# Layer 1 of a two-layer spectral convolution: the array S built once in compact form and copied into place by twelve DMAs

## The chip, the cores and the metric

The kernel runs on the 8 cores of one Trainium2 chip (two dies of four cores); each core computes one sample of the batch of 8. The metric is device microseconds of the slowest core, median of three runs.

## The reference, cut to what matters

```python
def _L1_conv_ref(x, conv, skip_kernel, skip_bias):     # x here: the group-normalised input (N, 256, 256, 64)
    w = conv[0] + 1j * conv[1]
    x_ft = jnp.fft.rfftn(x, axes=(-3, -2))
    x_ft_trunc = x_ft[..., :MODES, :MODES, :]          # 16 x 16 modes
    out_trunc = jnp.einsum('bxyi,xyio->bxyo', x_ft_trunc, w)
    ...
    spectral = jnp.fft.irfftn(out_ft, s=spatial, axes=(-3, -2))
    skip = x @ skip_kernel + skip_bias
    return spectral + skip
x = x + _L0_conv_ref(_gn(x), ...)                      # layer 0, same structure, then silu
x = x + _L1_conv_ref(_gn(x), ...)                      # layer 1, the one that the change touches
```

The inverse transform has two steps. From the mixed modes (called rows, 31 real numbers per channel and column mode) a first product with the table D gives S: for each of 256 columns w and each of 64 channels, 31 numbers. A second product with the table G turns the 31 numbers into the 256 image rows. The skip term and the input itself are one 64x64 product on the layer's input.

## The kernel before

The program has five parts that follow one another: `first_pass` (forward transform and statistics of the input), `mixing(0)`, `layer0_pass`, `mixing(1)` and `layer1_pass`. Only the last is touched. It writes the 16.8 MB result of a core in 16 units of 1 MB (`UNITS`), each of 4 steps (`UC`), so 64 steps `t`.

Accuracy is kept with fp16 pairs: S is stored in `S16` as 93 rows (`K3 = 3 * KR`, `KR` = 31), the high part of S, the low part, and the high part again, against the table `G16` with its own high, high, low rows. The three row groups of S come out of TensorE together: the fp16 rows `Q16` hold three copies side by side (made by two DVE copies, L545 and L546), so that a product of L565 fills 93 PSUM rows. `s_high` (ScalarE, L573) rounds the 93 rows to fp16 with the middle 31 masked to zero, `s_split` (DVE, L580) subtracts that and writes S16. S has 32 such pieces: 8 (`S_EARLY`) ahead of the loop, 24 inside it, at the steps of `S_AT`. `S_NEEDED` makes TensorE wait for the 8, 16 or 32 finished pieces at steps 0, 16 and 32.

A step of the loop does: 8 products of S16 with a quarter of G16 into a PSUM bank (L1233); every fourth step the 32 products of the skip term of the unit (L1214, on four row groups, input tile turned by the DVE transposes of L593); possibly a piece of S. Six PSUM banks (`BR`) hold sums and two (`Sp`) hold pieces of S. ScalarE brings the banks out to SBUF (L1258); DVE does one of four in the second half (`by_dve`, L1289). Three buffers `done` (`OU`) take the finished units. On the queue of SyncE `store(u)` (L1197) writes a finished unit to HBM, and one `load` (L1190) brings back the 2 MB of the layer's input that have no room in SBUF. The bringing out of unit u waits in `put_out` until the store of unit u - 3 has landed, because it reuses that buffer:

```python
eng.wait_ge(z_ready, g + 1)
wait_past(eng, stored[u % OU], 16 * (u // OU))
```

Transfers of SyncE go out in the order in which its program has them, all on one queue (q1). Every semaphore of a transfer counts to 16. Elsewhere in the program `load_skip` (L365) brings in the skip weights (two transfers of 64 rows) and the bias (one transfer of a single row); it is called once per layer.

Of the kernel before, what the change touches and what calls it, by code (L numbers as in the profile page):

```python
# [137 lines left out]
def program(nc, x, xt, W0, b0, fw, conv, W1, b1, tab_d, tab_f32, tab_g, tab_join0, tab_join1, tab_r, out):  # L138
# [4 lines left out]
    with ctx:  # L143
# [413 lines left out]
        def s_before(n):  # L557

            return n - 3 if n < S_EARLY else max(n - 1, S_EARLY)
# [575 lines left out]
        def layer1_pass():  # L1135
            KR = 31
            K3 = 3 * KR
            with ExitStack() as c:  # L1138
# [3 lines left out]
                def sem(name):  # L1142
                    return c.enter_context(nc.semaphore(f"{name}_2"))

                def banks(name, count):
                    return [c.enter_context(nc.psum_tensor(f"{name}{j}_2", [P, CH], F32)) for j in range(count)]
# [7 lines left out]
                Rp, Sp = banks("Rp", BR), banks("Sp", 2)  # L1154
                loaded = [sem(f"x1_loaded{s}") for s in range(SLOTS)]
                stored = [sem(f"out_stored{s}") for s in range(OU)]
                high, low, third, q_ready = sem("rows_high"), sem("rows_low"), sem("third_rows"), sem("rows_ready")
                s_ready, sh_ready, s_done = sem("s_ready"), sem("s_high_ready"), sem("s_done")
                z_ready, out_act, out_dve = sem("sum_ready"), sem("out_by_act"), sem("out_by_dve")
                STEPS = range(-S_EARLY, NCH + LAG)  # L1160
                UC = NCH // UNITS


                def by_dve(g):
# [10 lines left out]
                def put_out(eng, g):  # L1175

                    u, quadrant = g // UC, g % UC
                    eng.wait_ge(z_ready, g + 1)
                    wait_past(eng, stored[u % OU], 16 * (u // OU))
                    to = done[u % OU].rearrange("p (w b q h) -> p q (w b) h", w=8, b=HB, q=4)[:, quadrant]  # L1180
                    return to, Rp[g % BR][:, :].rearrange("p (n h) -> p n h", h=32)
                block = c.enter_context(nc.Block())

                @block.sync
                def _(sp):
# [19 lines left out]
                @block.tensor  # L1205
                def _(pe):
                    def skip_product(u, k):

                        for quadrant in range(4):
                            rows = slice(32 * quadrant, 32 * quadrant + 32)  # L1210
                            xv = tiles[rows, SLOT1[u // HB]].rearrange("p b (n w two k h) -> p n two k w b h",
                                                                       n=2, w=8, two=2, k=2)[:, u % HB]
                            for odd in range(2):
                                last = nc.tensor.matmul(  # L1214
                                    Rp[(UC * u + quadrant) % BR][C * odd:C * odd + C, :].rearrange("p (w b h) -> p w b h", w=8, b=HB),
                                    Wq[rows, k, :], xv[:, odd, k], start=u == 0 and k == 0, stop=u > 0 and k == 1)
                            if u and k == 1:
                                last.then_inc(z_ready, 1)
                    for t in STEPS:
                        if t == -S_EARLY:  # L1220
                            pe.wait_ge(turned_tiles, UC)
                            skip_product(0, 0)
                        if t == 4 - S_EARLY:
                            skip_product(0, 1)
                        if 0 <= t < NCH:
                            st, half, quadrant = t // SCH, t // UC % HB, t % UC
                            if t in S_NEEDED:
                                pe.wait_ge(s_done, S_NEEDED[t])
                            if t >= BR:
                                wait_out(pe, t - BR)  # L1230
                            for wp in range(8):
                                w0 = (MW * COLUMNS1[st] + 16 * half + 2 * wp) % (W // 2)
                                last = nc.tensor.matmul(Rp[t % BR][:, C * wp:C * wp + C].rearrange("p (b h) -> p b h", b=HB),  # L1233
                                                        S16[0:K3, t // HC, w0:w0 + 2, :].rearrange("p w c -> p (w c)"),
                                                        G16[0:K3, :].rearrange("p (b q h) -> p b q h", b=HB, q=4)[:, :, quadrant],
                                                        start=t >= UC and wp == 0, stop=t < UC and wp == 7)
                            if t < UC:
                                last.then_inc(z_ready, 1)
                            elif quadrant == 3:
                                pe.wait_ge(turned_tiles, t + 1)  # L1240
                                skip_product(t // UC, 0)
                                skip_product(t // UC, 1)
                        if t in S_AT:
                            n = S_AT[t]
                            if n < S_EARLY:
                                pe.wait_ge(q_ready, n * QG // S_EARLY + 1)

                            wait_past(pe, s_done, s_before(n))
                            s_product(s_bank(Sp, Rp[4:], n), Q16, n, S_OPS[n][0]).then_inc(s_ready, 1)

                @block.scalar
                def _(act):
                    rows_by_act(range(HIGH_BEFORE), Qf, Q16, high, third)
                    for t in STEPS:
                        g = t - LAG
                        if 0 <= g < NCH and not by_dve(g):
                            to, bank = put_out(act, g)
                            nc.scalar.activation(to, bank, ACT.Copy, scale=itau[:, 0:1]).then_inc(out_act, 1)  # L1258
                        if t in S_AT:
                            n = S_AT[t]  # L1260
                            act.wait_ge(s_ready, n + 1)

                            wait_past(act, s_done, n - 2 + 1)
                            s_high(s_bank(Sp, Rp[4:], n), K3, 1, Sh, n).then_inc(sh_ready, 1)
                            if n == 1:
                                rows_by_act(range(HIGH_BEFORE, QG), Qf, Q16, high, third)

                @block.gpsimd
                def _(pool):
                    rows_by_pool(pool, Q16, high, third)  # L1270

                @block.vector
                def _(v):
                    for t in STEPS:
                        rows_by_dve(v, t, Qf, Q16, high, low, third, q_ready)
                        if t - 1 in S_AT:
                            n = S_AT[t - 1]
                            v.wait_ge(sh_ready, n + 1)
                            s_split(s_bank(Sp, Rp[4:], n), K3, Sh, S16, n).then_inc(s_done, 1)
                        j = t + TURNED_EARLY  # L1280
                        if TURNED_EARLY <= j < NCH:
                            st = j // SCH
                            if j % SCH == 0 and st >= SLOTS:
                                v.wait_ge(loaded[SLOT1[st]], 16)
                            turn_tile(j).then_inc(turned_tiles, 1)
                        g = t - LAG
                        if 0 <= g < NCH and by_dve(g):
                            to, bank = put_out(v, g)
                            nc.vector.tensor_scalar(to, bank, itau[:, 0:1], None, ALU.mult).then_inc(out_dve, 1)  # L1289


        tiles = keep("tiles", [P, SLOTS, HB, MW * C])
# [68 lines left out]
```

## Time and profile before

| | before |
|---|---|
| median of 3 runs | 362.25 us (361.67 to 363.35) |
| the profiled execution | 362.26 us; span of its slowest core 360.5 us |
| the other cores | 353.9 to 359.6 us |
| mean granted TensorE clock, by core | 0.879 to 0.899 |
| PE busy | 280.0 us (78%) |
| DVE busy | 238.2 us (66%) |
| ACT busy | 179.3 us (50%) |
| moved by DMA | 87.56 MB, mean 243 GB/s |

The span runs from the first to the last instruction of a core. The last pass begins at 268.7 us of it. PE is TensorE's matmuls, PEld its weight loads, DVE the vector engine, ACT ScalarE, POOL GpSimd, SP the queue of SyncE. [...]

### The profile page before, as it was taken

Reading aid. Unit: us, or ns where it says so; the run is one execution under the profiler, and the core shown is the slowest. Engines: PE = TensorE matmul, PEld = TensorE weight load, DVE = VectorE, ACT = ScalarE, POOL = GpSimd, SP = SyncE. Lnnn points to the kernel's source line nnn. Section 1 sums busy time; section 2 is a strip of 40 time slices with the busy share of each in tenths; the row PEclk is TensorE's granted clock in tenths of the full one; section 3 lists DMA queues with packets and bytes.
Section 4 is the critical chain, followed back from the end, with each engine's and each line's share of the span. In section 5 each row is a group of like instructions: output and inputs, shape, how many; then the busy total and the mean of one; then the engine's idle time right before and its main releaser. Section 6 shows DMA issues by size and latency. Waiting matters only on the chain. (4 is left out here: it accounts for less than half of the span.)

```text
span 360.5 us, 7572 instructions; the slowest of 8 cores (353.9 to 360.5 us)
## 1 busy us (share of the span) xinstructions
PE 280.0 (78%) x2932; PEld 176.3 (49%) x2932; DVE 238.2 (66%) x790; ACT 179.3 (50%) x315; POOL 88.8 (25%) x92
## 2 busy tenths in 40 slices
PE   0559945973974699999999999787958888779992
PEld 0112511441432499886877878345425644444541
DVE  0078759937501581387795899795949857877961
ACT  1012411343311966787865645633457567874552
POOL 0000000004000018876878888900201000000000
PEclk9998998796989759999999999956896598978998
DMA  7997999999899964696977894770700088435877
GB/s 201 306 330 249 282 333 333 349 342 335 292 310 326 333 279 155 194 290 240 285 252 235 249 264 135 241 217 4 242 3 0 2 252 333 204 151 232 337 312 291
DMA packets 14232, 87.56 MB, mean 243 GB/s; under 512 B 1812, under 2 KB 2420, under 8 KB 6772
## 3 DMA queue, kind: packets, MB, share of 16 engines
q1 hardware_dynamic: 14196, 87.08, 72.7%
q8 instruction: 23, 0.38, 0.5%
q14 instruction: 13, 0.11, 0.1%
HBM read 68.20 MB, written 18.87 MB: 242 GB/s over the span
## 5 line engine op out<-in xcount | busy, mean ns | idle before, releaser
L1106 POOL TENSOR_TENSOR tiles<-tiles,act_out 128x512 f32<-128x512 f32 x64 | 80.3, 1272 | 25.0 <-ACT act_out L1070 24.5
L997 PE MATMUL Rp<-Wskip,xts 128*128 128x128 f32 x512 | 71.6, 285 | 4.0 <-PEq L601 2.8
L997 PEld LDWEIGHTS Rp<-Wskip,xts 128*128 128x128 f32 x512 | 68.8, 199 | 8.7 <-issue 3.9
L225 DVE BATCH_NORM_STATS2 bst<-tiles 128x6 f32<-128x64 f32 (+1 forms) x352 | 57.3, 240 | 8.1 <-POOL tiles L1106 8.0
L225 DVE BATCH_NORM_STATS2 rows<-tiles 128x6 f32<-128x256 f32 x128 | 42.2, 408 | 27.0 <-DMA tiles<-in_x 26.9
L580 DVE TENSOR_TENSOR S<-Sp,Sh 99x512 f16<-99x512 f32 (+1 forms) x56 | 37.5, 673 | 29.6 <-ACT Sh L573 29.6
L178 PE MATMUL Yp<-tiles,tab 128*64 128x512 f32 x128 | 35.3, 702 | 27.4 <-DMA tiles<-in_x 14.3
L1070 ACT ACTIVATE act_out<-Rp,itau 128x512 f32<-128x512 f32 x64 | 43.7, 684 | 19.5 <-PE Rp L1009 18.5
L573 ACT ACTIVATE Sh<-Sp,tab 99x512 f16<-99x512 f32 (+1 forms) x56 | 38.2, 685 | 21.4 <-PE Sp L565 17.2
L593 DVE STREAM_TRANSPOSE tiles<-tiles 128x512 f32<-128x512 f32 x64 | 41.6, 682 | 0.0
L1214 PE MATMUL Rp<-tiles,Wskip 32*64 32x512 f32 x512 | 38.6, 716 | 1.9 <-PEq L601 1.9
L465 ACT ACTIVATE xts<-Yp 128x512 f32<-128x512 f32 x16 | 9.6, 597 | 51.9 <-PE Yp L178 51.9
L178 PEld LDWEIGHTS Yp<-tiles,tab 128*64 128x64 f32 x128 | 9.9, 160 | 51.1 <-DMA tiles<-in_x 19.8
L565 PE MATMUL Sp<-D,rows 96*99 96x64 f16 (+3 forms) x320 | 27.8, 229 | 6.2 <-DVE S L580 5.0
L565 PEld LDWEIGHTS Sp<-D,rows 96*99 96x99 f16 (+1 forms) x320 | 23.7, 142 | 16.6 <-DVE S L580 7.8
L1258 ACT ACTIVATE xts<-Rp,itau 128x512 f32<-128x512 f32 x38 | 24.4, 684 | 11.5 <-PE Rp L1214 10.1
L1233 PE MATMUL Rp<-G,S 93*128 93x64 f16 x512 | 24.4, 201 | 5.7 <-ACT xts L1258 3.1
L772 ACT ACTIVATE rows<-Ob_m 128x512 bf16<-128x512 f32 x16 | 10.1, 630 | 34.3 <-DVE Ob_m L649 34.3
L1233 PEld LDWEIGHTS Rp<-G,S 93*128 93x128 f16 x512 | 20.1, 103 | 14.4 <-issue 7.0
L649 DVE TENSOR_TENSOR Ob_m<-Op_m,tab 128x512 f32<-128x512 f32 x16 | 10.9, 682 | 22.0 <-PE Op_m L838 21.9
L1009 PE MATMUL Rp<-S,G 99*128 99x512 f16 x64 | 24.6, 387 | 0.1
L676 POOL TENSOR_TENSOR rows<-Xall,rs_m 128x128 f32<-128x128 f32 x4 | 1.7, 420 | 85.9 <-DVE rs_m L696 85.9
(162 smaller groups left out, 285.6 us busy)
## 6 DMA issues: line engine op xcount, KB each, us to landing
tiles<-in_x SPq DMA_DIRECT2D x11, 2048.0 KB, 19.2
xts<-in_xt SPq DMA_DIRECT2D x32, 512.0 KB, 5.4
out<-xts SPq DMA_DIRECT2D x11, 1024.0 KB, 4.9
tiles<-in_fw SPq DMA_DIRECT2D x4, 2048.0 KB, 18.7
more_weights_ahead<-in_fw SPq DMA_DIRECT2D x3, 2048.0 KB, 34.1
S<-in_conv SPq DMA_DIRECT2D x6, 1024.0 KB, 8.6
out<-rows SPq DMA_DIRECT2D x5, 1024.0 KB, 4.9
xts<-in_fw SPq DMA_DIRECT2D x1, 2048.0 KB, 13.7
```

Source lines behind the costliest of these rows:

```text
L178: last = nc.tensor.matmul(bank[rows * t:rows * t + rows, :], Fh[:, hb, 0:rows], tile[:, hb].rearrange("p (w c) -> p w c", c=C)[:, wide * j ...
L225: return nc.vector.bn_stats(bst[:, st, g, :], tiles.rearrange("p t b (w c) -> p (t b w) c", c=C)[:, :, 2 * g:2 * g + 2])
L565: last = nc.tensor.matmul(bank[0:K3, width * u:width * u + width], Q16[:, o0 + u].rearrange("p a k -> p (a k)"), D16[:, P * half + w0:P * ...
L573: return nc.scalar.activation(Sh[0:K3, n % 2, :].rearrange("p (w o) -> p w o", o=o), bank[0:K3, :].rearrange("p (o w) -> p w o", o=o), ACT ...
L580: return nc.vector.tensor_tensor(S16[0:K3, half, w0:w0 + width, o0:o0 + o], bank[0:K3, :].rearrange("p (o w) -> p w o", o=o), Sh[0:K3, n % ...
L593: return nc.vector.transpose(block, block)
L997: last = nc.tensor.matmul(Rp[ch % BR][:, P * i:P * i + P], xts[:, u % XT, P * wp:P * wp + P], Wskip[:, :], start=i == 0, stop=False)
L1009: nc.tensor.matmul(Rp[t % BR][:, :], G16[0:K3, P * hb:P * hb + P], S16[0:K3, t // HC, w0:w0 + 8, :].rearrange("p w c -> p (w c)"), start=F ...
L1070: nc.scalar.activation(act_out[:, ch % AO, :], Rp[ch % BR][:, :], ACT.Silu, scale=itau[:, 0:1])\
L1106: nc.gpsimd.tensor_tensor(chunk(ch), chunk(ch), act_out[:, ch % AO, :], ALU.add).then_inc(x1_ready, 1)
L1214: last = nc.tensor.matmul(Rp[(UC * u + quadrant) % BR][C * odd:C * odd + C, :].rearrange("p (w b h) -> p w b h", w=8, b=HB), Wq[rows, k, : ...
L1233: last = nc.tensor.matmul(Rp[t % BR][:, C * wp:C * wp + C].rearrange("p (b h) -> p b h", b=HB), S16[0:K3, t // HC, w0:w0 + 2, :].rearrange ...
```

## The change

Rows are now kept once, 32 wide (`Q16`, the last one zero), not three times. The products of S with D go to four column groups of TensorE: group j (32 PSUM rows, 31 of them real) makes the 64 columns w of quarter j for 8 channels. Eight such pieces of 32 products each hold all of S. ScalarE writes their fp16 high part to `High`, DVE the low part to `Low`, both 128 rows x 64 columns x 64 channels. Twelve DMAs on SyncE's queue copy them into S16: for each of the four quarters `j` the high part twice and the low part once, each 31 rows of 8 KB (254 KB). They stand in SyncE's program ahead of the first store.

The loop then has no work on S. `sums(u)` waits for the three copies of its quarter (`s_in`), order of quarters 0, 1, 3, 2: quarter 0 serves units 0 to 3, quarter 1 units 4 to 7, quarters 3 and 2 alternate by two units from unit 8 on, and quarter 2 is first used by unit 10. All eight PSUM banks hold sums, so two units are under way; the skip products of unit u wait until unit u - 2 is brought out. DVE brings out one bank of four in every unit, two in the last two.

```diff
-                BR, OU, LAG = 6, 3, 4
+                BR, JW = 8, W // 4
                 S16 = sb("S16", [P, 2, W // 2, C], F16)
-                Sh = sb("Sh", [P, 2, CH], F16)
-                Q16, Qf = rows16(KR), rows32(KR)
+                High, Low = sb("High", [P, JW, C], F16), sb("Low", [P, JW, C], F16)
+                Qf = rows32(KR)
+                Q16 = rows_room[0:96, 0:C * R2].rearrange("p (c k) -> p c k", c=C)
...
                 def by_dve(g):
-                    return g // UC >= UNITS // 2 and g % UC == 1 or g == NCH - 1
+                    return g % UC == 1 or g % UC == 3 and g // UC >= UNITS - 2
...
+                def s_of(n):
+
+                    own = slice(8 * n, 8 * n + 8)
+                    return High[:, :, own], Low[:, :, own], Rp[4 + n % 4][:, :].rearrange("p (o w) -> p w o", o=8)
...
+                    sp.wait_ge(s_high, 8)
+                    for j in J_ORDER:
+                        for term, part in ((0, High), (2, High), (1, Low)):
+                            if term == 1:
+                                sp.wait_ge(s_low, 8)
+                            sp.dma_start(S16[KR * term:KR * term + KR, j // 2, JW * (j % 2):JW * (j % 2) + JW, :],
+                                         part[32 * j:32 * j + KR]).then_inc(s_in[j], 16)
...
+                    def sums(u):
+
+                        pe.wait_ge(s_in[COLUMNS1[u // HB] // 2], 48)
...
+                    for n in range(8):
+                        if n % 2 == 0:
+                            pe.wait_ge(low, n // 2 + 1)
+                            pe.wait_ge(third, n // 2 + 1)
+                        wait_past(pe, s_low, n - 3)
+                        for i in range(8):
+                            for j in range(4):
+                                last = nc.tensor.matmul(Rp[4 + n % 4][32 * j:32 * j + R2, JW * i:JW * i + JW], Q16[:, 8 * n + i],
+                                                        D16[:, JW * j:JW * j + JW], start=True, stop=True)
+                        last.then_inc(s_ready, 1)
+                    skip_product(0, 1)
+                    for u in range(1, UNITS):
+                        pe.wait_ge(turned_tiles, UC * (u + 1))
+                        if u == 1:
+                            pe.wait_ge(s_low, 8)
+                        else:
+                            for quadrant in range(4):
+                                wait_out(pe, UC * (u - 2) + quadrant)
+                        skip_product(u, 0)
+                        skip_product(u, 1)
+                        if u == 1:
+                            sums(0)
+                        sums(u)
...
+                    for g in range(QG):
+                        split(slice(0, R2), g).then_inc(high, 1)
...
+                    for n in range(8):
+                        s_by_act(n)
...
+                    for n in range(8):
+                        v.wait_ge(s_high, n + 1)
+                        there, to, bank = s_of(n)
+                        nc.vector.tensor_tensor(to, bank, there, ALU.subtract).then_inc(s_low, 1)
+                    for j in range(TURNED_EARLY, 2 * UC):
+                        turn(j)
```

TensorE from the first sums of the last pass on, before (L1233 are the sums, L1214 the skip products, L565 the pieces of S):

```order
L1233 MATMUL Rp_2<-G,S_2 128x64 x40
L565 MATMUL Sp_2<-D,rows 93x64 x8
L1233 MATMUL Rp_2<-G,S_2 128x64 x8
L565 MATMUL Sp_2<-D,rows 93x64 x8
L1233 MATMUL Rp_2<-G,S_2 128x64 x8
L565 MATMUL Sp_2<-D,rows 93x64 x8
L1233 MATMUL Rp_2<-G,S_2 128x64 x8
L1214 MATMUL Rp_2<-tiles,Wskip 64x512 x16
```

and now the same engine from the start of the last pass (L1253 are the pieces of S, L1229 the skip products, L1239 the sums):

```order
L1229 MATMUL Rp_2<-tiles,Wskip 64x512 x8
L1253 MATMUL Rp_2<-D,rows 32x64 x256
L1229 MATMUL Rp_2<-tiles,Wskip 64x512 x24
L1239 MATMUL Rp_2<-G,S_2 128x64 x64
L1229 MATMUL Rp_2<-tiles,Wskip 64x512 x16
L1239 MATMUL Rp_2<-G,S_2 128x64 x32
```

All products of S now stand in one row ahead of the first sums, and the last two rows repeat to the end, once for each unit. (The listing counts a product of fp32 operands once, where the trace has two.)

The queue of SyncE in the last pass, before:

```order
L1197 DMA out<-xts 128x2048 [waits out_by_act_2]
L1190 DMA tiles<-x_dram 128x2x2048 [waits sum_ready_2]
L1197 DMA out<-xts 128x2048 [waits out_by_act_2]
L1197 DMA out<-rows 128x2048 [waits out_by_act_2]
```

and now:

```order
L1211 DMA S_2<-High 31x4096 [waits s_high_2]
L1211 DMA S_2<-High 31x4096
L1211 DMA S_2<-Low 31x4096 [waits s_low_2]
L1211 DMA S_2<-High 31x4096 x2
L1211 DMA S_2<-Low 31x4096 [waits s_low_2]
L1211 DMA S_2<-High 31x4096 x2
L1211 DMA S_2<-Low 31x4096 [waits s_low_2]
L1211 DMA S_2<-High 31x4096 x2
L1211 DMA S_2<-Low 31x4096 [waits s_low_2]
L1205 DMA out<-xts 128x2048 [waits out_by_act_2,out_by_dve_2]
L1198 DMA tiles<-x_dram 128x2x2048 [waits sum_ready_2]
L1205 DMA out<-xts 128x2048 [waits out_by_act_2,out_by_dve_2]
```

Twelve transfers of 31 rows now stand ahead of the first store and of the load; the rest keeps its order.

## Rows read from the trace of the kernel before

**Rows 1.** The page: clock, DMA share and rate in 40 slices, packets, queue.
```profile
PEclk9998998796989759999999999956896598978998
DMA  7997999999899964696977894770700088435877
...
DMA packets 14232, 87.56 MB, mean 243 GB/s; under 512 B 1812, under 2 KB 2420, under 8 KB 6772
...
q1 hardware_dynamic: 14196, 87.08, 72.7%
```
**Rows 2.** Timeline of the last pass: start us, us, engine line op.
```profile
268.76 3.71 ACT L527 ACTIVATE rows<-rows,tau 32x496 f16<-32x496 f32 x5 [1.01 <-PEq L601]
...
269.51 0.72 DVE L549 SCALAR_TENSOR_TENSOR rows<-rows,tau 32x496 f16<-32x496 f32 x1 [1.27 <-ACT rows L527]
...
272.37 1.49 PE L565 MATMUL Rp<-D,rows 96*93 96x64 f16 x16 [0.59 <-DVE rows L546]
...
280.90 2.32 PE L1233 MATMUL Rp<-G,S 93*128 93x64 f16 x40 [2.08 <-DVE S L580]
...
286.56 3.31 PE L1214 MATMUL Rp<-tiles,Wskip 32*64 32x512 f32 x32
...
328.99 1.97 PE L1214 MATMUL Rp<-tiles,Wskip 32*64 32x512 f32 x32
...
334.32 0.75 DVE L1289 TENSOR_SCALAR xts<-Rp,itau 128x512 f32<-128x512 f32 x1
```
**Rows 3.** The chain that ended last, in the loop's first half.
```profile
293.57 0.24 PE Rp L1233 x8
...
295.71 0.49 PE Sp L565 x8
...
296.22 0.69 ACT Sh L573
...
296.93 0.69 DVE S L580
297.62 0.62 DVE tiles L593
298.24 0.59 DVE S L580
```
**Rows 4.** The same chain in the second half: one unit.
```profile
331.71 0.64 PE Rp L1233 x16
332.36 1.89 PE Rp L1214 x30
...
334.26 0.69 ACT xts L1258
...
335.01 0.64 PE Rp L1233 x16
```
**Rows 5.** Stretches: busy us of PE, PEld, DVE, ACT, POOL; clock; DMA share, GB/s.
```profile
281.00:287.00 6.00, 6.00 (x96) 5.64 (x104) 5.23 (x9) 3.79 (x7) 0.00 (x0) 0.50 0.01 3
...
333.30:336.60 3.30, 3.12 (x80) 1.64 (x72) 3.16 (x6) 1.84 (x3) 0.00 (x0) 1.00 0.78 323
...
334.00:336.00 2.00, 1.82 (x48) 1.28 (x48) 1.86 (x4) 1.74 (x3) 0.00 (x0) 1.00 1.01 418
```
**Rows 6.** Issues on DMA queues: times, KB each, median us to landing.
```profile
out<-xts SPq DMA_DIRECT2D x11, 1024.0 KB, 4.9
...
Wd<-in_W SPq DMA_DIRECT2D x4, 16.0 KB
...
bd<-in_b SPq DMA_DIRECT2D x2, 0.2 KB
rows<-in_tab_join SPq DMA_DIRECT2D x1, 32.0 KB, 1.7
```
**Rows 7.** The DMA view of 268 to 361 us, the last pass alone.
```profile
DMA packets 2588, 19.06 MB, mean 205 GB/s; under 512 B 272, under 2 KB 272, under 8 KB 272
...
q1 hardware_dynamic: 2576, 18.88, 52.1%
```

More of the change, by code:

```diff
@@ L1181, in put_out, with sixteenth @@
                     return to, Rp[g % BR][:, :].rearrange("p (n h) -> p n h", h=32)
+                def s_of(n):
+                    own = slice(8 * n, 8 * n + 8)
+                    return High[:, :, own], Low[:, :, own], Rp[4 + n % 4][:, :].rearrange("p (o w) -> p w o", o=8)
+                def sixteenth(rows, g):
+                    return rows[:, 16 * g:16 * g + 16, 0:KR]
                 block = c.enter_context(nc.Block())
@@ L1213, in skip_product @@
                             for odd in range(2):
-                                last = nc.tensor.matmul(
+                                nc.tensor.matmul(
                                     Rp[(UC * u + quadrant) % BR][C * odd:C * odd + C, :].rearrange("p (w b h) -> p w b h", w=8, b=HB),
-                                    Wq[rows, k, :], xv[:, odd, k], start=u == 0 and k == 0, stop=u > 0 and k == 1)
-                            if u and k == 1:
-                                last.then_inc(z_ready, 1)
@@ L1219, in _ @@
[L1219 to L1230, printed above, removed]
+                                    Wq[rows, k, :], xv[:, odd, k], start=k == 0, stop=False)
@@ L1231, in _ @@
+                    def sums(u):
+                        pe.wait_ge(s_in[COLUMNS1[u // HB] // 2], 48)
+                        for quadrant in range(UC):
                             for wp in range(8):
-                                w0 = (MW * COLUMNS1[st] + 16 * half + 2 * wp) % (W // 2)
-                                last = nc.tensor.matmul(Rp[t % BR][:, C * wp:C * wp + C].rearrange("p (b h) -> p b h", b=HB),
-                                                        S16[0:K3, t // HC, w0:w0 + 2, :].rearrange("p w c -> p (w c)"),
+                                w0 = MW * COLUMNS1[u // HB] + 16 * (u % HB) + 2 * wp
+                                last = nc.tensor.matmul(Rp[(UC * u + quadrant) % BR][:, C * wp:C * wp + C].rearrange("p (b h) -> p b h", b=HB),
+                                                        S16[0:K3, w0 // (W // 2), w0 % (W // 2):w0 % (W // 2) + 2, :].rearrange("p w c -> p (w c)"),
@@ L1235, in _ @@
                                                         G16[0:K3, :].rearrange("p (b q h) -> p b q h", b=HB, q=4)[:, :, quadrant],
[L1236 to L1249, printed above, removed]
+                                                        start=False, stop=wp == 7)
+                            last.then_inc(z_ready, 1)
@@ new lines, in _ @@
+                    pe.wait_ge(turned_tiles, UC)
+                    skip_product(0, 0)
+                    for n in range(8):
[8 more added lines that the diff above has]
+                        last.then_inc(s_ready, 1)
@@ L1251, in _, with split @@
                 @block.scalar
                 def _(act):
[L1253 to L1266, printed above, removed]
+                    def split(rows, g):
+                        return nc.scalar.activation(sixteenth(Q16[rows], g), sixteen(Qf, g), ACT.Copy, scale=tau[0:R2, 0:1])
@@ new lines, in s_by_act @@
+                    def s_by_act(n):
+                        act.wait_ge(s_ready, n + 1)
+                        to, _, bank = s_of(n)
+                        nc.scalar.activation(to, bank, ACT.Copy).then_inc(s_high, 1)
+                    for g in range(QG):
+                        split(slice(0, R2), g).then_inc(high, 1)
+                        if g < THIRD_BY_ACT:
+                            split(slice(2 * R2, 3 * R2), g).then_inc(third, 1)
+                    for n in range(8):
+                        s_by_act(n)
@@ L1268, in _ @@
+                    for g in range(NCH):
+                        if not by_dve(g):
+                            nc.scalar.activation(*put_out(act, g), ACT.Copy, scale=itau[:, 0:1]).then_inc(out_act, 1)
                 @block.gpsimd
                 def _(pool):
-                    rows_by_pool(pool, Q16, high, third)
+                    for g in range(THIRD_BY_ACT, QG):
+                        pool.wait_ge(high, g + 1)
+                        pool.wait_ge(third, g)
+                        nc.gpsimd.tensor_copy(sixteenth(Q16[2 * R2:], g), sixteenth(Q16[0:R2], g)).then_inc(third, 1)
@@ L1272, in _, with turn @@
                 @block.vector
                 def _(v):
[L1274 to L1289, printed above, removed]
+                    def turn(j):
+                        st = j // SCH
+                        if j % SCH == 0 and st >= SLOTS:
+                            v.wait_ge(loaded[SLOT1[st]], 16)
+                        turn_tile(j).then_inc(turned_tiles, 1)
@@ new lines, in _ @@
+                    nc.vector.memset(Q16[:, :, KR], 0.0)
+                    for g in range(QG):
+                        v.wait_ge(high, g + 1)
+                        nc.vector.scalar_tensor_tensor(out=sixteenth(Q16[R2:2 * R2], g), in0=sixteen(Qf, g), scalar=tau[0:R2, 0:1],
+                                                       in1=sixteenth(Q16[0:R2], g), op0=ALU.mult, op1=ALU.subtract).then_inc(low, 1)
+                    for n in range(8):
+                        v.wait_ge(s_high, n + 1)
+                        there, to, bank = s_of(n)
+                        nc.vector.tensor_tensor(to, bank, there, ALU.subtract).then_inc(s_low, 1)
@@ new lines, in _ @@
+                    for j in range(TURNED_EARLY, 2 * UC):
+                        turn(j)
+                    for u in range(UNITS):
+                        for j in range(UC * (u + 2), min(UC * (u + 3), NCH)):
+                            turn(j)
+                        for g in range(UC * u, UC * u + UC):
+                            if by_dve(g):
+                                to, bank = put_out(v, g)
+                                nc.vector.tensor_scalar(to, bank, itau[:, 0:1], None, ALU.mult).then_inc(out_dve, 1)
```

12 lines of the change are left out of this document (6 added, 6 removed).

## The prediction

> **What bounds the kernel now.** The change touches only the last pass, so I first looked on the page where that pass lies in the 40 slices: from slice 30 on the granted clock falls to 0.5 and 0.6 for a while and the DMA share is near zero for three slices [rows 1]. Nothing is written to HBM while the first quarter of S is made. Then I read the timeline from 268.7 us. The pass begins at 268.76 with ScalarE's six roundings of the rows, the first sums start at 280.90, and that wait is for the last early piece of S [rows 2]: 12.1 us of opening.
>
> Then I read the chain of waits in the loop. In the first half it goes round from a product of S to ScalarE's rounding, to DVE's subtraction, through a transpose to the next subtraction, and back to TensorE [rows 3]: the work on S sets the pace. The skip products of unit 1 start at 286.56, those of unit 8 at 328.99: seven units in 42.4 us, 6.1 us each [rows 2]. In the second half, with S finished, a unit takes 335.01 - 331.71 = 3.30 us: 0.64 sums, 1.89 skip products, 0.69 ScalarE and some issue, and again 0.64 sums of which most lies beside ScalarE [rows 4]. PE is busy 3.12 of 3.30 us there, DVE 3.16, DMA share 0.78 at 323 GB/s [rows 5]. So a loop without S runs at about 3.2 us a unit, and this is all that the change can bring: eight units at 6.1 to 3.2 us.
>
> Last the DMA rows. In a stretch where all engines are full, 418 GB/s at a share of 1.01 is 418 / (16 x 1.01) = 25.9 GB/s for each of the 16 engines [rows 5]; over the whole span it is 87.08 MB / (0.727 x 360.5 us x 16) = 20.8 GB/s [rows 1]. These are the two ends for what one engine moves.
>
> **How many engines a transfer uses** decides this case. A transfer closes with one packet of 4 bytes on each engine that it ran on. In the last pass 17 transfers (16 stores, one load) leave 272 packets under 512 B, which is 17 x 16, beside 16 x 128 + 256 of data, 2576 in all [rows 7]. Over the whole execution the 19 groups of issues sum to 91 transfers. Their small data packets are 4 x 64 of the skip weights, 2 of the bias and 128 of the last join table [rows 6], 386 together; 1812 - 386 = 1426 closing packets [rows 1], and 1426 = 89 x 16 + 2 x 1. So the 89 transfers of 128, 96 or 64 rows ran on 16 engines and the two of a single row on one each: a transfer is dealt out by its rows. All row counts that got 16 engines divide by 16, into equal shares. The new copies have 31 rows, and 31 cannot be dealt into equal shares on any number of engines except one. No row shows an uneven deal, so I take one engine for each of the twelve. The bounds are one engine (31 packets of 8 KB one after the other) and sixteen (two packets at most on any).
> [...] No run here shows 31 rows yet.
>
> **The change, part by part.**
> *Rows and copies of rows.* Six roundings on ScalarE and four subtractions of 0.72 us on DVE stay; the eight DVE copies (L545, L546), two of which stood ahead of each pair of products, go. The first product of S can start when the first subtraction ends, 269.51 + 0.72, so at about 270.3 [rows 2].
> *Products of S.* Before: 16 products in 1.49 us at half clock, 93 ns each [rows 2]. Now 256 of 32 columns of weights and 64 of data. The sums' products (128 and 64) take 0.64 us for 16 at full clock, 40 ns [rows 4], as little as 0.24 us for 8, 30 ns [rows 3], and 2.32 us for 40 at half clock, 58 ns [rows 2]. At 30 ns all 256 take 7.7 us, at 58 ns 14.8; with a quarter of the sums' weights, but mostly at half clock, I take 40 ns, 10.2 us. ScalarE and DVE need 8 x 0.69 each and follow one piece behind. S is complete at 270.3 + 10.2 + 0.05 + 0.69 + 0.69 = 282.0 us (279.4 to 286.6).
> *The twelve copies.* 31 x 8192 B = 254 KB each; on one engine at 25.9 GB/s 9.8 us, at 20.8 GB/s 12.2 us. Twelve follow each other on the same engine: 118 us (147 us at the slow rate). I take 25.9, the rate of the stores in this very pass, since nothing else runs beside the copies. A store takes 4.9 us to land [rows 6] with 64 KB per engine, 2.5 us of data, so 2.4 us are fixed, half of it ahead of the data. The copies end at 282.0 + 1.2 + 118 = 401.3 us. Quarter 0 is there at 314, quarter 1 at 343.
> *What waits for them.* TensorE makes unit 0 to 2 after 314, and they are brought out. Their three stores and the 2 MB load are issued, but the copies stand ahead of them on the queue, so on that one engine their share waits until 401.3. Unit 3 reuses the buffer of unit 0, so its bringing out waits for that store; units 3 and 4 fill the eight banks and TensorE stops. This is the stall that I expect to see, some 80 us.
> *After 401.3.* On that engine: store 0 (8 packets, 2.5 us) lands at 405.0, the load (16 packets) ends at 408.9, stores 1 and 2 land at 412.7 and 415.2. Unit 3 is out at 405.0 + 1.84 = 406.9 (three banks of ScalarE [rows 5]), unit 4 at 414.6. TensorE, which stood still, begins at half clock as it did at 281 to 287 [rows 5]: unit 5 takes 3.31 + 32 x 0.058 = 5.2 us [rows 2] and is done at 412.1, unit 6 runs from 414.6 to 419.8, unit 7, part of it at full clock, to 424.3. Eight units more at 32 x 0.040 + 1.89 = 3.17 us end at 449.7. Here the loop without S works at the pace that it was made for. The last banks are out at 450.5 and the last store lands 4.9 us later: 455.4 us.
> *Cover.* The transposes of DVE (4 x 0.62 a unit [rows 3]) and its 0.75 us [rows 2], 3.2 in all, stay beside TensorE's 3.17; with the copies gone they would be next in line, a few tenths in all. The bringing out by ScalarE, 1.84 a unit, has room.
>
> **The sum.** Span 360.5 -> 455.4 us; outside the span lie 362.26 - 360.5 = 1.76 us, which gives **457 us**. The profiled execution (362.26) equals the median of the runs (362.25), so no correction is due. Ends of this case: S early and a warm TensorE after the stall take 2.6 + 4 us off, 450; copies at 20.8 GB/s and S late add 28.4 + 4.6, 490.
>
> **Rivals.**
> *Spread copies, faster.* If the 31 rows are dealt over sixteen engines, a copy costs two packets, 0.64 us, and all twelve 7.7 us: they end near 291 and quarter 0 is there at 286, hidden behind the skip products of unit 1 (transposes 6 and 7 until 283.3, then 3.31 us at half clock: 286.6). The two first units' sums take 64 x 0.058 = 3.7 us: 290.3. Fourteen units of 3.17 us end at 334.7, the last store lands at 340.4, the time is 342 us. DMA isn't the bound: 7.7 + 16 x 2.5 + 5.1 us of data in 57 us. Everything in rows 3 to 5 speaks for this saving; what speaks against it is the count of closing packets alone. It decides from the point where a copy costs under about 3.5 us: the stores then begin no later than now. Range 338 to 352.
> *One engine, but stores not held behind the copies.* If the shares of the stores overtake, only the sums wait. Unit 10 needs quarter 2, there at 402.5; it and units 11 to 15 take 1.9 + 15.9 + 2 us for the clock, plus 0.8 and 4.9: span 428, time 430 us. The stores and copies share one queue, which speaks against it.
> *The copies are slow also when spread* (sixteen engines, but TensorE kept at half clock by waits on DMA, 5.2 us a unit in place of 3.17): 16 x 2 us on 342 is 374. The loop held full clock at a PE share of 3.12 in 3.30 [rows 5], so I give it next to nothing.
>
> **How the numbers follow.** One engine with the stores behind: 0.80, since every transfer that the trace has fits the rule of equal shares. One engine, overtaking stores: 0.05. Spread: 0.15, of which 0.01 is lost to the clock or comes out level. A measurement of this kernel tells about 0.5% from no change. Faster 0.14, same 0.01, slower 0.85. Range 430 to 490: it takes the ends of the first case (450 to 490) and reaches down to the overtaking one; the faster case (338 to 352) is left out, as no more than 2 in 10 lie there and beyond.
>
> **What would show it.** In the profile of the changed kernel: copies that land 10 us apart and reach 120 us for the last; a DMA share of about 1/16 between 283 and 400; closing packets that count 1 and not 16 for each copy; TensorE idle from before 330 to about 400, with SP's stores landing 80 us after issue; then 3.2 us a unit. The forecast is wrong if the first three copies have landed by 290. If they land at 314 but the first store does so long before 400, the queue's order is what I had wrong.

## The result

| | before | after |
|---|---|---|
| median | 362.17 us (361.67 to 363.35) | 456.88 us (454.95 to 458.36) |
| the profiled execution | 362.26 us, span 360.5 | 454.95 us, span 452.9 |
| ratio after / before | | 1.2551, interval 1.2488 to 1.2615 |

The change makes the kernel 94.7 us slower. The forecast was 457 us, in a range of 430 to 490. (Both kernels have four runs here, so the median before differs a little from the 362.25 given above.)

The page of the profile after. The digits answer to [rows 1], those of PEclk in tenths of full speed:

```profile
PEclk9999889688859999999998897655955555557997
DMA  8979999999965795777555410000000006616887
GB/s 210 325 263 282 334 341 336 339 328 332 342 228 162 213 273 208 263 259 257 183 174 202 131 66 5 25 26 28 27 26 26 27 26 220 262 48 253 334 329 289
DMA packets 14615, 90.61 MB, mean 200 GB/s; under 512 B 1824, under 2 KB 2432, under 8 KB 6784
```

From slice 25 to slice 32 (counted from 0), some 90 us, the core moves 25 to 28 GB/s at a DMA share of 0.06 (345 to 365 us, below): one engine of sixteen at work. The bytes that it moves in slices 33 and 34 are shares of the first stores and of the load on the other engines. Packets under 512 B went from 1812 to 1824, so the twelve copies left twelve closing packets, one each. In the trace the closing packets are records of 4 bytes: SyncE's queue has 1426 of them before and 1438 after. In time, the same on the queue of SyncE (the second number is how long the queue's entry took):

```profile
281.22 1.33 SPq L1211 DMA_DIRECT2D S<-High  x2
...
309.90 18.88 SPq L1211 DMA_DIRECT2D S<-High  x2
328.82 9.42 SPq L1211 DMA_DIRECT2D S<-Low  x1
...
357.42 9.62 SPq L1211 DMA_DIRECT2D S<-Low  x1
367.22 9.44 SPq L1205 DMA_DIRECT2D out<-xts  x1
376.71 2.81 SPq L1198 DMA_DIRECT2D tiles<-x_dram  x1
```

After the first few an entry takes 9.42 us or more, about as long as the engine takes for one copy. Quarters 0 and 1 arrive at 312.81 and 341.79 us (below), three copies or 28.98 us apart, so a copy takes 9.66 us, and 253,952 B in 9.66 us is 26.3 GB/s. TensorE and ScalarE in the same time, with the idle time ahead of each row in brackets:

```profile
312.81 3.60 PE L1239 MATMUL Rp<-G,S 93*128 93x64 f16 x64 [25.90 <-DMA S<-Low]
...
341.79 1.89 PE L1239 MATMUL Rp<-G,S 93*128 93x64 f16 x32 [16.82 <-DMA S<-Low]
406.30 3.72 PE L1229 MATMUL Rp<-tiles,Wskip 32*64 32x512 f32 x32 [62.62 <-DVE tiles L593]
409.95 1.19 PE L1239 MATMUL Rp<-G,S 93*128 93x64 f16 x32
413.69 3.58 PE L1229 MATMUL Rp<-tiles,Wskip 32*64 32x512 f32 x32 [2.55 <-DVE tiles L593]
```
```profile
319.47 1.85 ACT L1287 ACTIVATE rows<-Rp,itau 128x512 f32<-128x512 f32 x3 [2.16 <-PE Rp L1239]
404.31 1.84 ACT L1287 ACTIVATE xts<-Rp,itau 128x512 f32<-128x512 f32 x3 [82.99 <-DMA out<-xts]
```

Quarter 0 is there at 312.8, quarter 1 at 341.8. TensorE stands still twice: 16.8 us until quarter 1 is there, and 62.6 us behind unit 4. ScalarE waits 83 us for the first store, brings unit 3 out at 404.31 to 406.15, and TensorE goes on at 406.30. The view puts TensorE's wait down to a transpose of DVE; but the product starts 0.15 us after ScalarE's last bank, and the program has it wait for that bank too: ScalarE, held by the store, is the one. A name in brackets is the last one by the profile, and here the row of ScalarE corrects it.

Once the jam is gone the loop runs as it was made to (stretches, columns as in [rows 5]):

```profile
345.00:365.00 20.00, 0.00 (x0) 0.00 (x0) 0.00 (x0) 0.00 (x0) 0.00 (x0) 0.50 0.06 26
418.00:443.00 25.00, 25.00 (x547) 13.39 (x551) 23.24 (x38) 15.67 (x26) 0.00 (x0) 1.00 0.84 341
```

### The profile page after: what moved, and what is told of

It reads as the page before. It is cut to its first block and busy times, and to the rows that moved or that the text cites. A ratio compares the mean times of both kernels' runs of the same rounds, so it can differ in the third digit from the quotient of the medians.

```text
span 452.9 us, 7650 instructions; the slowest of 8 cores (445.4 to 452.9 us)
## 1 busy us (share of the span) xinstructions
PE 266.6 (59%) x2996; PEld 166.0 (37%) x2996; DVE 227.4 (50%) x768; ACT 159.6 (35%) x282; POOL 89.0 (20%) x92
## 2 busy tenths in 40 slices
DMA packets 14615, 90.61 MB, mean 200 GB/s; under 512 B 1824, under 2 KB 2432, under 8 KB 6784
## 5 line engine op out<-in xcount | busy, mean ns | idle before, releaser
L1229 PE MATMUL Rp<-tiles,Wskip 32*64 32x512 f32 x512 | 38.6, 714 | 67.8 <-DVE tiles L593 65.9
L997 PEld LDWEIGHTS Rp<-Wskip,xts 128*128 128x128 f32 x512 | 70.3, 202 | 9.4 <-issue 5.6
L1320 DVE TENSOR_SCALAR xts<-Rp,itau 128x512 f32<-128x512 f32 x12 | 8.6, 727 | 115.7 <-DMA out<-xts 87.3
L1287 ACT ACTIVATE xts<-Rp,itau 128x512 f32<-128x512 f32 x32 | 19.7, 686 | 130.1 <-DMA out<-xts 92.8
L178 PE MATMUL Yp<-tiles,tab 128*64 128x512 f32 x128 | 34.4, 688 | 27.0 <-DMA tiles<-in_x 13.6
L1239 PE MATMUL Rp<-G,S 93*128 93x64 f16 x512 | 20.0, 203 | 42.7 <-DMA S<-Low 42.7
L1229 PEld LDWEIGHTS Rp<-tiles,Wskip 32*64 32x64 f32 x512 | 10.7, 152 | 80.8 <-DVE tiles L593 67.8
L593 DVE STREAM_TRANSPOSE tiles<-tiles 128x512 f32<-128x512 f32 x64 | 40.0, 677 | 0.0
L1239 PEld LDWEIGHTS Rp<-G,S 93*128 93x128 f16 x512 | 18.1, 104 | 57.3 <-DMA S<-Low 45.3
L580 DVE TENSOR_TENSOR S<-Sp,Sh 99x512 f16<-99x512 f32 x28 | 19.1, 684 | 22.3 <-ACT Sh L573 22.3
L573 ACT ACTIVATE Sh<-Sp,tab 99x512 f16<-99x512 f32 x28 | 19.1, 687 | 10.8 <-PE Sp L565 8.3
L178 PE MATMUL Fp<-tiles,tab 128*32 128x512 f32 x128 | 17.0, 604 | 2.3 <-POOL tiles L1106 2.3
```

Source lines behind the costliest of these rows:

```text
L178: last = nc.tensor.matmul(bank[rows * t:rows * t + rows, :], Fh[:, hb, 0:rows], tile[:, hb].rearrange("p (w c) -> p w c", c=C)[:, wide * j ...
L573: return nc.scalar.activation(Sh[0:K3, n % 2, :].rearrange("p (w o) -> p w o", o=o), bank[0:K3, :].rearrange("p (o w) -> p w o", o=o), ACT ...
L593: return nc.vector.transpose(block, block)
L997: last = nc.tensor.matmul(Rp[ch % BR][:, P * i:P * i + P], xts[:, u % XT, P * wp:P * wp + P], Wskip[:, :], start=i == 0, stop=False)
L1229: nc.tensor.matmul(Rp[(UC * u + quadrant) % BR][C * odd:C * odd + C, :].rearrange("p (w b h) -> p w b h", w=8, b=HB), Wq[rows, k, :], xv[: ...
L1239: last = nc.tensor.matmul(Rp[(UC * u + quadrant) % BR][:, C * wp:C * wp + C].rearrange("p (b h) -> p b h", b=HB), S16[0:K3, w0 // (W // 2) ...
```

## The experiments

Times of experiments are given as ratios to the kernel before, run beside them on the same chip.

**1. Copies of 32 rows.** The zero row is copied too, and G16 gets a zero row for each term, so K3 is 96.

```diff
-            KR = 31
-            K3 = 3 * KR
+            KR, KT = 31, 32
+            K3 = 3 * KT
...
-                            sp.dma_start(S16[KR * term:KR * term + KR, j // 2, JW * (j % 2):JW * (j % 2) + JW, :],
-                                         part[32 * j:32 * j + KR]).then_inc(s_in[j], 16)
+                            sp.dma_start(S16[KT * term:KT * term + KT, j // 2, JW * (j % 2):JW * (j % 2) + JW, :],
+                                         part[32 * j:32 * j + KT]).then_inc(s_in[j], 16)
```


> The copies move 32 rows each in place of 31 (the row added is the zero row; the sums run over 96 rows in place of 93). Theory (31 rows go to one engine, because they can't be dealt into equal shares; 32 rows go to 16 engines): a copy takes about 0.7 us, 16 closing packets for each copy, first sums near 287, no stall, time 338 to 348 us. Rival (copies from SBUF to SBUF are slow whatever their rows, or the queue hands transfers of this kind to one engine): copies still 9.7 us apart, time 450 us or more.

Measured: 0.9839 (0.9757 to 0.9920), 356.5 us. One row more and 100 us less. First sums at 285.94. The page counts sixteen closing packets for each copy, 2004 - 1812 = 12 x 16:

```profile
DMA packets 14807, 90.71 MB, mean 257 GB/s; under 512 B 2004, under 2 KB 2612, under 8 KB 6964
```

So the rival, that such copies are slow or go to one engine whatever their rows, is out. But the time missed the expectation's 338 to 348: two stops of TensorE remained.

```profile
303.19 3.72 PE L1233 MATMUL Rp<-tiles,Wskip 32*64 32x512 f32 x32 [4.15 <-DVE tiles L597]
306.84 1.60 PE L1243 MATMUL Rp<-G,S 96*128 96x64 f16 x32
313.30 3.72 PE L1233 MATMUL Rp<-tiles,Wskip 32*64 32x512 f32 x32 [4.86 <-DVE tiles L597]
```
```profile
285.00:295.00 10.00, 9.66 (x169) 5.79 (x162) 7.99 (x14) 5.54 (x9) 0.00 (x0) 0.70 0.99 215
...
318.00:344.00 26.00, 26.00 (x561) 13.73 (x559) 23.44 (x38) 15.83 (x26) 0.00 (x0) 1.00 0.87 347
```

While the copies run the engines are busy 0.99 of the time but move 215 GB/s: 13.6 GB/s each, half of what one engine had alone. So the 3.15 MB of the twelve copies take 15 us, not 8; the stores land late (6.4 us and more after their issue in the median, 4.9 before), and units 5 and 6 begin after a stop and at half clock (0.50 from 303 to 307 us and from 313.3 to 317; the skip products take 3.72 us in place of 1.97).

**2. The same bytes as 16 + 15 rows.** A quarter's semaphore now counts to 96, and TensorE waits for that.

```diff
+                            for a, b in ((0, 16), (16, KR)):
+                                sp.dma_start(S16[KR * term + a:KR * term + b, j // 2, JW * (j % 2):JW * (j % 2) + JW, :],
+                                             part[32 * j + a:32 * j + b]).then_inc(s_in[j], 16)
```


> Each copy of 31 rows is cut into one of 16 rows and one of 15 rows, 24 transfers for the same bytes. Theory (a transfer runs on the largest number of engines up to 16 that divides its rows): 16 engines and 15 engines, so the 24 transfers leave 12 x 16 + 12 x 15 = 372 closing packets, the copies are done some 10 us after S is, time 338 to 350 us. Rival (few rows are what makes it slow, only multiples of 32 or 64 spread): 15 rows on one engine, 4.7 us each, 56 us in all, time about 395 us.

Measured: 0.9935 (0.9901 to 0.9969), 360.3 us. Packets under 512 B are 2184, and 2184 - 1812 = 372: 16 and 15 engines, as the theory has it. But the copies move only 150 GB/s (281 to 295 us) at a DMA share of 0.92, where the twelve of 32 rows moved 215. The engines are busy, but each is slower: 150 / (16 x 0.92) = 10.2 GB/s for 13.6. Whether that comes from the smaller transfers or from the fewer rows of each is not shown; it was not foreseen, and the time lies above the expected 338 to 350.

**3. Other row counts: 28 + 3, 25 + 6, 24 + 7, 21 + 10**, one cut for each quarter, with the same wait for 96.

```diff
+                            cut = (28, 25, 24, 21)[J_ORDER.index(j)]
+                            for a, b in ((0, cut), (cut, KR)):
```


> Each copy of 31 rows is cut in two by row counts that differ by quarter: 28 + 3, 25 + 6, 24 + 7, 21 + 10. Theory (the largest number up to 16 that divides the rows): 14 + 3, 5 + 6, 12 + 7 and 7 + 10 engines, three times each: 192 closing packets for the copies, so packets under 512 B on the page are 1812 + 192 = 2004; a 25-row copy moves slowest, 5 packets on each of 5 engines. Rival (any count that isn't prime spreads over as many engines as it has rows, up to 16): 3 x (16 + 3 + 16 + 6 + 16 + 7 + 16 + 10) = 270 closing packets, 2082. Time 355 to 372 us.

Measured: 367.2 us in a single run, within the expected 355 to 372 (the kernel before took 369.1 on this chip), and on the page:

```profile
DMA packets 14795, 90.61 MB, mean 248 GB/s; under 512 B 2004, under 2 KB 2612, under 8 KB 6964
```

2004 is to the packet what the largest divisor up to 16 gives; 2082 was the rival's. While these copies run, from 285 to 303 us, the DMA share is 0.54 and the rate 148 GB/s: part of the sixteen engines has no share of them. That a copy of 25 rows is the slowest was expected too, and is not shown, as the copies overlap.

**4. The 31-row copies from GpSimd's queue.** The block of copies moves, unaltered, from SyncE's program to GpSimd's.

> The twelve copies of 31 rows are issued from GpSimd's queue, the stores stay with SyncE. Theory by rows alone (the deal goes by the row count, whoever issues): still one engine and 9.7 us a copy; the stores now share that engine from a queue of their own, so that they land within 20 us and the end is set by quarter 2, with 30 us of stores and load between: 440 to 460 us. Rival (the other issuing path deals 31 rows over 16 engines, two at most on each): copies done within 12 us, time 338 to 350 us.

Measured: 0.9843 (0.9747 to 0.9938), 357.5 us. The theory by rows alone falls for this queue: the DMA view has 576 packets on GpSimd's queue, 12 x 31 of data and 12 x 17 small ones. So the same 31 rows went to sixteen engines: that fits 16 closing packets each (and one small packet more for each copy, which no run explains), and a DMA share of 0.96 at 206 GB/s from 280 to 290 us.

```profile
q0 software_dynamic: 576, 3.05, 7.6%
...
S<-High POOLq DMA_DIRECT2D x8, 248.0 KB, 7.3
```

So of the two queues tried only SyncE's went by the divisor, and moving one block of code undoes the loss without a change of layout.

**5. The stores and the load from GpSimd's queue, the copies left on SyncE's.**

> The twelve copies stay on SyncE's queue, the stores and the load go to GpSimd's queue. Theory (what held the first store for 90 us was the order of one queue on the one engine): the first store lands within 20 us of its issue, units 3 to 7 follow as their quarters arrive, the end is set by quarter 2, pushed back by the stores' shares on that engine (10 x 2.5 + 5 us): 430 to 455 us. Rival (the stores are held by the engine itself while it copies, whatever the queue): first store lands near 400 again, 455 us or more.

Measured: 1.2639 (1.2552 to 1.2727), 458.8 us; the end is 4 us above the theory's range of 430 to 455, but its mechanism is there:

```profile
324.18 1.84 ACT L1271 ACTIVATE xts<-Rp,itau 128x512 f32<-128x512 f32 x3 [5.29 <-DMA out<-xts]
```
```profile
PE Rp L1223 <- DMA S<-Low: 107.4, 4, 31.7
```

Unit 3 is brought out at 324 (404 after the change): the first store, issued at 313.28, landed within 11 us. What held it in the changed kernel was the order of one queue, in SyncE's program and on the engine. Nothing is won, since TensorE now waits 107.4 us for the four quarters themselves, the last at 427.1: the one engine is the bound either way, and the stores' shares on it push the copies back.

**6. Copies from 128 rows to 128 rows.** Same bytes, 2 KB a row. S16 then doesn't hold S, so the sums, which read only the columns that the copies fill, are of other numbers.

```diff
+                            w0 = 16 * term
+                            sp.dma_start(S16[:, j // 2, JW * (j % 2) + w0:JW * (j % 2) + w0 + 16, :],
+                                         part[:, w0:w0 + 16]).then_inc(s_in[j], 16)
```


> The twelve copies keep their 256 KB each but run from 128 rows to 128 rows, 2 KB a row, so S16 doesn't hold S (the output is not the reference's). Theory (copies between 32 rows and 32 rows run at half an engine's rate, because so few rows of SBUF are read and written at once; with all rows they run at full rate): the twelve take about 8 us in place of 15, 380 to 420 GB/s, time 346 to 352 us. Rival (any copy from SBUF to SBUF on 16 engines is held to 210 GB/s): still 15 us, time as the 32-row kernel.

Measured: 0.9602 (0.9537 to 0.9666), 354.2 us where the kernel before took 369.1 on this chip. A copy of the high part lands after 3.1 us, not 5.1. The whole stretch of copies (columns as in [rows 5]):

```profile
285.00:292.00 7.00, 5.90 (x112) 3.08 (x112) 5.36 (x10) 2.31 (x5) 0.00 (x0) 0.73 0.89 335
```

That is 335 / (16 x 0.89) = 23.5 GB/s for each engine, where the copies of 32 rows had 13.6, and single slices of 2 us reach 384 GB/s. The copies come near the theory's 380 to 420 GB/s and don't reach it over the stretch; the 354.2 us lie above its 346 to 352, on a chip where the kernel before is 7 us slower too. The half rate of experiment 1 is thus not a matter of copies from SBUF to SBUF. The new copies differ in two things, in the rows touched and in the bytes of a row; the stores, whose rows have 8 KB like those of experiment 1, reach 418 GB/s from 128 rows [rows 5], so it is the rows touched that fit both. These rates, 215 GB/s from 32 rows and 335 from 128, are for transfers of 256 KB that follow each other; what makes the 32 rows slower, no run shows.

**7. Half of the copies later; then the load later too.** Copies of quarter 3 go behind store 1, of quarter 2 behind store 3; in the second kernel also the load behind store 5.

```diff
+                    todo += [(12, copies, J_ORDER[2]), (20, copies, J_ORDER[3])]
```
```diff
-                    todo = [(SCH * (SLOT1.index(SLOT1[st]) + 1), load, st) for st in range(SLOTS, MSTEPS)]
+                    todo = [(28, load, st) for st in range(SLOTS, MSTEPS)]
```


> As the 32-row copies, but only the six copies of quarters 0 and 1 stand ahead of the first store; those of quarter 3 follow store 1, those of quarter 2 follow store 3. Theory (what keeps the 32-row kernel near 356 and not at 342 is that 15 us of copies hold back stores 0 to 2, so TensorE stands still before units 5 and 6 and falls to half clock): one of the two stops goes or shrinks, time 348 to 353 us. Rival (the sum of all bytes on the queues binds, wherever they stand): same as the 32-row kernel within 1.5 us.

> As the one with late copies, and the 2 MB load, which unit 14 needs, moved from behind store 0 to behind store 5. Theory (early queue positions are what cost): 3 to 8 us below the 32-row kernel, 343 to 351 us, TensorE at full clock from unit 2 on. Rival (the bytes only move, and the load then holds back stores 6 and 7): no gain over the kernel with late copies, a stop of TensorE near units 8 to 10.

Measured: 0.9715 (0.9644 to 0.9786) and 0.9718 (0.9664 to 0.9773), 360.5 and 358.9 us where the kernel before took 369.1; both times are above the expected ones (348 to 353 and 343 to 351). The 32-row kernel did not run on this chip; its ratio elsewhere, 0.9839 (0.9757 to 0.9920), overlaps with both, so that a gain over it is not shown here. The second, without a gain over the first, misses its theory of 3 to 8 us. In it TensorE runs almost without a break to 314 us, and then:

```profile
318.29 3.32 PE L1236 MATMUL Rp<-tiles,Wskip 32*64 32x512 f32 x32 [4.28 <-DVE tiles L597]
...
330.83 3.72 PE L1236 MATMUL Rp<-tiles,Wskip 32*64 32x512 f32 x32 [4.91 <-DVE tiles L597]
```

The stops come 15 and 18 us later than in experiment 1 (303.19 and 313.30), and stay: the rival of the second expectation.

**8. Five buffers for finished units**, alone and with the late copies and load; the 32-row kernel and the late kernel again as their base on one chip.

```diff
-                done = [*parts_of(xts_flat, 2, UNIT), rows_flat[:, 0:UNIT]]
+                done = [*parts_of(xts_flat, 2, UNIT), rows_flat[:, 0:UNIT], *(tiles[:, SLOT1[1], b, :] for b in range(HB))]
```


> The 32-row copies, with five buffers for finished units in place of three (the two more lie in the input tile that units 2 and 3 have used up). Theory (what is left of the loss is a backlog of 15 us of copies and 5 us of load ahead of the stores, which three buffers turn into stops of TensorE, and each stop costs half clock on top): five buffers take up 6 us more of it, the stops before units 5 and 6 go, time 7 to 12 us below the kernel with 32-row copies on the same chip. Rival (the queues are simply full from 281 us to the end): within 2 us of it.

> Five buffers and late copies and load together. Theory: nothing stops TensorE any more, first sums near 286 + 16 units in 2.94 us each + the last store: the lowest time of all, 10 to 15 us below the kernel with 32-row copies. Rival: the loop's 2.94 us a unit is below what copies, load and stores need in DMA time, so the end is set by DMA and it equals the five-buffer kernel.

> The kernel with 32-row copies again, on the same chip as the others of this set, as their base: 0.975 to 0.990 of the kernel before.

> The kernel with late copies and late load again, on the same chip. If places in the queue matter, 2 to 6 us below the kernel with 32-row copies; if only the bytes do, equal to it within 1.5 us.

| kernel | ratio | interval |
|---|---|---|
| 32 rows | 0.9815 | 0.9766 to 0.9865 |
| 32 rows, late copies and load | 0.9783 | 0.9732 to 0.9834 |
| 32 rows, five buffers | 0.9764 | 0.9695 to 0.9833 |
| 32 rows, five buffers, late | 0.9779 | 0.9723 to 0.9836 |

The four can't be told apart: the intervals overlap (the third rests on two runs only), and the medians are 355.5, 354.3, 354.4 and 355.4 us. Expected were 2 to 6 us below the 32-row kernel for the late copies if places in the queue mattered, 7 to 12 for five buffers, and 10 to 15 for both. The theory of queue places and buffers falls. The last kernel of the table shows why:

```profile
310.00:315.00 5.00, 4.68 (x107) 2.40 (x92) 5.00 (x9) 2.76 (x5) 0.00 (x0) 1.00 0.99 328
315.00:320.00 5.00, 4.73 (x101) 2.58 (x108) 4.79 (x9) 3.19 (x6) 0.00 (x0) 1.00 1.00 275
320.00:325.00 5.00, 3.38 (x80) 1.64 (x64) 1.47 (x3) 0.00 (x0) 0.00 (x0) 1.00 0.99 388
...
335.00:340.00 5.00, 4.13 (x104) 2.57 (x96) 1.41 (x2) 1.37 (x3) 0.00 (x0) 1.00 1.02 349
340.00:345.00 5.00, 0.00 (x0) 0.00 (x0) 1.41 (x2) 1.26 (x2) 0.00 (x0) 0.72 1.01 360
345.00:350.00 5.00, 0.00 (x0) 0.00 (x0) 0.00 (x0) 0.00 (x0) 0.00 (x0) 0.50 0.96 401
```

TensorE is done at 340, the DMA share stays at 0.96 to 1.03 from 290 to 350, and the last stores drain for 10 us more. Here the engines are full from the copies to the end. From 310 to 350, with the copies over, they move 349 GB/s on average, not 418: 18.9 MB of stores and load at 349 are 54.2 us, with 15 us of copies 69.2, and 280.5 + 69.2 = 349.7; the cores' spans are 343.4 to 354.4. Why a long full stretch moves less than 2 us of [rows 5], no run separates.

The 32-row kernel gets to the same time another way. Its DMA share is 0.91 from 290 to 345; it loses time in the two stops, and from 318 on TensorE sets the pace, busy for 26.00 of 26 us at a DMA share of 0.87. Taking the stops away can save next to nothing, since the bytes alone need about as long.

## Why the prediction was right, and where it was not

- **One engine for 31 rows**: right. One closing packet per copy, 25 to 28 GB/s on the core at a DMA share of 0.06; experiment 1 turns the loss off, and the closing packets of 2 and 3 follow the divisor of the row count. But I had drawn it from transfers of 128, 96, 64 and 1 rows only. A deal to as many engines as there are rows, sixteen at most, fits those just as well (16, 16, 16 and 1), so that the count of closing packets before the change did not decide between the forecast and its main rival. The changed kernel did (12 closing packets and not 192), and so did the uneven cuts of experiment 3; the 15 rows of experiment 2 have 15 engines by either deal.
- **118 us of copies**: right. They took 9.66 us each by the quarters' arrival ((341.79 - 312.81) / 3) for 9.8 forecast; quarters 0 and 1 came at 312.8 and 341.8 for 314 and 343; the first store landed at 404.3 for 405.0. The 26.3 GB/s of the one engine lie a little above the 25.9 that I had called the upper end. That all twelve copies use the same engine was my assumption, shown by no row of before; the changed kernel shows it: at 357.4 us eleven copies have had their entry and seven have left their closing packet, so four are open, and the DMA share from 345 to 365 us is 0.06. The stall came in two parts, not in one: TensorE still made the sums of unit 4 at 341.8.
- **Stores held by the order of the queue**: right, and shown by experiment 5. What I had missed is that SyncE issues them late too: its entries for the last copy and the first store took 9.6 and 9.4 us, so store 0 had its entry from 367.2 to 376.7 and landed 37 us after the start of it, not 80. On the one engine it changed nothing.
- **S complete at 282.0**: DVE's last subtraction ended at 281.9, but by luck. The pass began 1.3 us later on this core than in the trace before (270.06 for 268.76), and took 11.9 us to this point where I had 13.2. The term for the 256 products was mis-sized: 10.2 us of steady products at 40 ns in the forecast; in the trace 8.9 us from first to last, of which about 4.1 are products (108 in 2.05 us at half clock, 19 ns each) and 4.8 are four gaps, two of them put down to DVE.
- **After the jam**: unit 5's 5.2 us at half clock came out as 406.30 to 411.14, 4.8, its sums already faster (1.19 us for 32, 1.89 at 341.79), and unit 6 ended at 418.3 for 419.8. Unit 7 had full clock already (1.00 from 418 to 443 us), and a unit at full clock took 2.94 us (1.90 + 1.04), not 3.17, since 32 sums in a row go at 33 ns each and not at 40. So the last sums ended at 444.8 for 449.7. What stands behind them took longer than forecast, 8.1 us for 5.7, since the last stores land 6.3 us or more after issue and not 4.9. These errors of both signs leave the spans, 455.4 and 452.9, only 2.5 us apart, so part of the nearness of 456.88 to 457 is luck.
- **The rival of spread copies, 342 us**: its mechanism is real, its sum was wrong in two terms. The copies take 15 us and not 7.7, as between 32 rows the sixteen engines moved 13.6 GB/s each, half of the 25.9; and stores that follow without a gap run at 349 GB/s and not at the 418 of a 2 us stretch. "DMA isn't the bound" was the step that failed: the saving in TensorE's loop is there (2.94 us a unit for 6.1), but DMA has next to no work in the pass until 281 us (3 GB/s from 268 to 281 us in experiment 1), and then some 69 us of it. The expectation of 338 to 348 us for the repaired kernel failed by the same step.
- **The rival of overtaking stores, 430 us**: when the stores were let past, the time did not fall, because I had left their own shares on the one engine out of its sum: quarter 2 came at 427.1 and not at 402.5.

The cheapest repair of the change, 32 rows in place of 31, is 1.9% faster than the kernel before (0.9815, 0.9766 to 0.9865), where the change as made is 25.5% slower. The lowest ratio on the last chip, five buffers, isn't told apart from it.

## What to carry to other kernels

Look at the row count of every transfer before its bytes: on SyncE's queue the closing packets of every row count tried here fit its largest divisor up to 16 (16 for 32 rows, 372 for twelve pairs of 16 and 15), and 31, a prime above 16, had one engine. Padding to 32 rows gave 0.9839 of the time before, issuing the 31 rows from GpSimd's queue 0.9843, the change as made 1.2551. Count closing packets in the profile; here they tell how many engines a transfer had, one packet at a DMA share of 0.06, sixteen at 0.99. And when a change takes work off the engine that sets the pace of a loop, sum the transfers of the stretch at the rate of a full, long stretch first (349 GB/s over 40 us here, not the 418 of 2 us): by that estimate it leaves 7 us of the 20 that the loop gives.

## What the runs showed of the hardware that I had not expected

- One engine alone moved 8 KB packets at 26.3 GB/s from SBUF to SBUF (DMA share 0.06); sixteen with copies of 32 rows moved 13.6 each (215 GB/s at 0.99).
- The same transfer of 31 rows had one engine from SyncE's queue (12 closing packets for 12 copies, DMA share 0.06) and sixteen from GpSimd's (204 small packets for 12 copies, share 0.96).
- SyncE's entry for store 0, a transfer of 128 rows, took 9.44 us (367.22 to 376.66) behind copies of 254 KB on one engine, as the copies' own entries did (9.42 to 9.62).
- 24 copies of 16 and 15 rows ran at 150 GB/s (281 to 295 us, DMA share 0.92) where 12 of 32 rows ran at 215 (285 to 295 us, 0.99).
